# Expert outputs of a mixture of experts: the wait between accumulating transfers taken from an on-chip table, and GpSimd's expert program unrolled

### What is the reference?

```python
x = x + attention(layernorm(x), ctx)           # earlier stages
h = layernorm(x).reshape(2048, 1024)
vals, idx = top_k(softmax(h @ gate_w.T), 2)
vals = vals / vals.sum(-1, keepdims=True)
w = zeros(2048, 16).at[rows, idx].set(vals)
gate_out = (h @ g.T).reshape(2048, 16, 112)
up_out = (h @ u.T).reshape(2048, 16, 112)
out = einsum('bei,hei,be->bh', silu(gate_out) * up_out, d, w)
x = x + out
```

### Which lines change?

The route stage makes one more table, `must`: for each tile the value that the semaphore of the other parity must have reached before its accumulation goes out. Where tile i has the same expert as tile i-1 it is 16 lower, which asks for tile i-3 instead of tile i-1 (tile i-2 is waited for by the copies to y, whose buffer it reads). GpSimd loads this value to a register and waits on it; the first three tiles keep constants. GpSimd's loop is unrolled, and the indirect DMAs take their index column straight from `row` and `token` where a column was copied to a tile of its own before. The spare rows are doubled, and unused slots of odd tiles point to the second half; their zeroing takes two stores.

```diff
--- before.py
+++ after.py
@@ -44,6 +44,7 @@
 WQ_RING = 3
 NE, INTER, TOPK = 16, 112, 2
 SLOTS = P
+STRICT = 3
 NST = (NT * TOPK + NE * (SLOTS - 1)) // SLOTS
 EPS = 1e-5
 NEWTON = 3
@@ -1294,6 +1295,10 @@
         tile_no = sb("tile_no", [P, COLS])
         passed = sb("passed", [P, NST, NE])
         owner = sb("owner", [P, NST])
+        same = sb("same", [P, NST])
+        adds = sb("adds", [P, COLS])
+        odd_spare = sb("odd_spare", [P, COLS])
+        listed_token = sb("listed_token", [P, NST])
         zeros = sb("zeros", [P, D // 4])
         lane = sb("lane", [P, SLOTS])
         spare = sb("spare", [P, 1])
@@ -1336,7 +1341,11 @@
                           allow_small_or_imprecise_dtypes=True).then_inc(consts, 1)
                 pool.iota(spare[:], pattern=[[0, 1]], base=NT, channel_multiplier=1,
                           allow_small_or_imprecise_dtypes=True).then_inc(consts, 1)
-                pool.wait_ge(consts, 6)
+                pool.iota(adds[:], pattern=[[16, COLS // 2], [16, 2]], base=0, channel_multiplier=0,
+                          allow_small_or_imprecise_dtypes=True).then_inc(consts, 1)
+                pool.iota(odd_spare[:], pattern=[[0, COLS // 2], [SLOTS, 2]], base=0, channel_multiplier=0,
+                          allow_small_or_imprecise_dtypes=True).then_inc(consts, 1)
+                pool.wait_ge(consts, 8)
 
                 pool.affine_select(out=before[:], in_=ones[:], compare_op=ALU.is_gt, fill=0.0, base=0,
                                    pattern=[[1, P]], channel_multiplier=-1).then_inc(consts, 1)
@@ -1352,17 +1361,18 @@
 
             @block.sync
             def _(sp):
-                sp.wait_ge(consts, 7)
-                sp.dma_start(keep["rest"].rearrange("p (a n) -> p a n", a=4),
-                             zeros[:].unsqueeze(1).broadcast_to([P, 4, D // 4])).then_inc(zero_out, 16)
+                sp.wait_ge(consts, 9)
+                for i in range(2):
+                    sp.dma_start(keep["rest"][i * SLOTS:(i + 1) * SLOTS, :].rearrange("p (a n) -> p a n", a=4),
+                                 zeros[:].unsqueeze(1).broadcast_to([P, 4, D // 4])).then_inc(zero_out, 16)
                 for e in range(0, NE, 4):
                     sp.dma_start(keep["down"][:, e * D:(e + 4) * D], io["down"][:, e * D:(e + 4) * D]).then_inc(keep["down_in"], 16)
-                sp.wait_ge(zero_out, 16)
+                sp.wait_ge(zero_out, 32)
 
             @block.tensor
             def _(pe):
 
-                pe.wait_ge(consts, 7)
+                pe.wait_ge(consts, 9)
                 pe.wait_ge(mask_done, 1)
                 flat = mask[:].rearrange("p t e -> p (t e)")
                 pe.matmul(ps_r[:].rearrange("p t e -> p (t e)"), before[:], flat, start=True, stop=True)
@@ -1403,7 +1413,7 @@
                     dve.wait_ge(stepped, n[0])
 
                 choose(dve, keep, CHOSEN_EARLY, NTILE)
-                dve.wait_ge(consts, 7)
+                dve.wait_ge(consts, 9)
                 dve.sem_inc(mask_done, 1)
 
                 dve.sem_inc(gap_done, 1)
@@ -1461,10 +1471,16 @@
                 then(dve.tensor_tensor(passed[:], tile_no[:, :NST].unsqueeze(2).broadcast_to([P, NST, NE]),
                                        ends[:].unsqueeze(1).broadcast_to([P, NST, NE]), ALU.is_ge))
                 then(dve.tensor_reduce(owner[:], passed[:], AX.X, ALU.add))
-                then(dve.tensor_scalar(keep["owner"][:], owner[:], float(NE - 1), None, ALU.min))
+                then(dve.tensor_scalar(owner[:], owner[:], float(NE - 1), None, ALU.min))
+                then(dve.tensor_copy(keep["owner"][:], owner[:]))
+                then(dve.memset(same[:, :STRICT], 0.0))
+                then(dve.tensor_tensor(same[:, STRICT:], owner[:, STRICT:], owner[:, STRICT - 1:NST - 1], ALU.is_equal))
+                then(dve.scalar_tensor_tensor(keep["must"][:], same[:], -16.0, adds[:, :NST], ALU.mult, ALU.add))
 
                 dve.wait_ge(hot_used, PARTS)
-                then(dve.tensor_scalar(keep["token"][:], ps_l[:, 0, :NST], spare[:, 0:1], None, ALU.add))
+                then(dve.tensor_scalar(listed_token[:], ps_l[:, 0, :NST], spare[:, 0:1], None, ALU.add))
+                then(dve.scalar_tensor_tensor(same[:], listed_token[:], float(NT), odd_spare[:, :NST], ALU.is_ge, ALU.mult))
+                then(dve.tensor_tensor(keep["token"][:], listed_token[:], same[:], ALU.add))
                 then(dve.tensor_scalar(keep["row"][:], ps_l[:, 0, :NST], spare[:, 0:1], float(NT - 1), ALU.add, ALU.min))
                 then(dve.tensor_copy(keep["weight"][:], ps_l[:, 1, :NST]))
                 then(dve.tensor_tensor(keep["weight"][:], keep["weight"][:], ps_l[:, 2, :NST], ALU.add))
@@ -1481,8 +1497,6 @@
         G = 2 * INTER
         ROWS = 2
         token, row, weight = keep["token"], keep["row"], keep["weight"]
-        row_now = [sb(f"row_now{i}", [P, 1], U32) for i in range(ROWS)]
-        token_now = [sb(f"token_now{i}", [P, 1], U32) for i in range(2)]
         x = [sb(f"x{i}", [P, D]) for i in range(ROWS)]
         x_t = [sb(f"x_t{i}", [P, KC, P]) for i in range(2)]
         gate = [sb(f"gate{i}", [P, INTER]) for i in range(2)]
@@ -1495,7 +1509,7 @@
         ps_g = [ps(f"g{i}", (P, 2, INTER)) for i in range(2)]
         ps_h = [ps(f"h{i}", (INTER, P)) for i in range(2)]
         ps_y = ps("y", (P, D))
-        row_done, token_done, waited = sem("row_done"), sem("token_done"), sem("waited")
+        waited = sem("waited")
         x_in = [sem(f"x_in{i}") for i in range(ROWS)]
         added = [sem(f"added{i}") for i in range(2)]
         x_turned, xt_done, g_ready, gate_done, hidden_done = (
@@ -1519,46 +1533,36 @@
 
             @block.gpsimd
             def _(pool):
-                def fetch(i, par):
-
-                    if not (isinstance(i, int) and i < ROWS):
+                def fetch(i):
+
+                    if i >= ROWS:
                         pool.wait_ge(x_turned, i - ROWS + 1)
-                    pool.tensor_copy(row_now[par][:], row[:, bass.ds(i, 1)]).then_inc(row_done, 1)
-                    pool.wait_ge(row_done, i + 1)
-                    pool.sem_inc(waited, 1)
                     pool.indirect_dma_start(
-                        out=x[par][:], out_offset=None, in_=keep["xn"][:, :],
-                        in_offset=bass.IndirectOffsetOnAxis(ap=row_now[par][:, 0:1], axis=0)).then_inc(x_in[par], 16)
-
-                def add(i, par, first=False):
-
-                    pool.tensor_copy(token_now[par][:], token[:, bass.ds(i, 1)]).then_inc(token_done, 1)
-                    pool.wait_ge(token_done, i + 1)
-                    if not first:
-                        pool.wait_ge(added[1 - par], (i + par) * 8)
+                        out=x[i % ROWS][:], out_offset=None, in_=keep["xn"][:, :],
+                        in_offset=bass.IndirectOffsetOnAxis(ap=row[:, i:i + 1], axis=0)).then_inc(x_in[i % ROWS], 16)
+
+                def add(i):
+
+                    if i >= STRICT:
+                        earlier = pool.value_load(keep["must"][0:1, i:i + 1], min_val=16, max_val=16 * NST)
+                        pool.wait_ge(added[1 - i % 2], earlier)
+                        pool.sem_inc(waited, 1)
+                    elif i:
+                        pool.wait_ge(added[1 - i % 2], (i + i % 2) * 8)
                     pool.wait_ge(y0_done, i + 1)
                     pool.wait_ge(y1_done, i + 1)
-                    pool.sem_inc(waited, 1)
                     pool.indirect_dma_start(
-                        out=out[:, :], out_offset=bass.IndirectOffsetOnAxis(ap=token_now[par][:, 0:1], axis=0),
-                        in_=y[par][:], in_offset=None, compute_op=ALU.add).then_inc(added[par], 16)
+                        out=out[:, :], out_offset=bass.IndirectOffsetOnAxis(ap=token[:, i:i + 1], axis=0),
+                        in_=y[i % 2][:], in_offset=None, compute_op=ALU.add).then_inc(added[i % 2], 16)
 
 
                 AHEAD = ROWS + 1
                 for i in range(AHEAD):
-                    fetch(i, i % ROWS)
-                fetch(AHEAD, AHEAD % ROWS)
-                add(0, 0, True)
-                pairs = (NST - AHEAD - 1) // 2
-                with pool.Fori(0, pairs) as two:
-                    for par in (1, 0):
-                        i = two * 2 + 2 - par
-                        fetch(i + AHEAD, 1 - par)
-                        add(i, par)
-                for i in range(2 * pairs + 1, NST):
+                    fetch(i)
+                for i in range(NST):
                     if i + AHEAD < NST:
-                        fetch(i + AHEAD, (i + AHEAD) % ROWS)
-                    add(i, i % 2)
+                        fetch(i + AHEAD)
+                    add(i)
                 for par in range(2):
                     pool.wait_ge(added[par], 16 * ((NST + 1 - par) // 2))
 
@@ -1740,6 +1744,7 @@
         keep_sb("gu_space", gu_shape, F32)
         keep["logits"] = keep_sb("logits", [P, NTILE, NE], F32)
```

(3 more changed lines are left out.)

### What does the profiler show before the change?

One profiled execution on the slowest core, in us unless ns is written; L12 is line 12 of the kernel. 1 busy time (PEld: TensorE's weight loads), 2 busy tenths in 40 slices (PEclk: granted clock), 3 DMA queues, 4 the chain that ended last, 5 costly groups with the idle time before them and its releaser, 6 DMA issues. The chain is left out here.

```text
span 1283.5 us, 23308 instructions
## 1 busy us (share of the span) xinstructions
PE 1106.5 (86%) x7511; PEld 888.7 (69%) x7512; DVE 715.9 (56%) x1398; ACT 529.1 (41%) x1481; POOL 587.2 (46%) x866
## 2 busy tenths in 40 slices
PE   6887899999668999989998999876489888888883
PEld 5776678888546888878886888665376666666662
DVE  5975767652476788778886888556611111111110
ACT  4311222020366777767775777223322222222221
POOL 6430254353677566655564665200533444444442
PEclk9988899999798999999999999988599999999997
DMA  8332463339729464736564530689746676767674
GB/s 288 121 99 99 149 175 105 113 111 184 192 89 234 95 181 114 184 101 173 136 147 135 142 111 36 229 326 362 198 111 137 144 149 145 149 147 149 145 158 69
DMA packets 90935, 196.81 MB, mean 153 GB/s; under 512 B 8352, under 2 KB 49824, under 8 KB 89248
## 3 DMA queue, kind: packets, MB, share of 16 engines
q1 hardware_dynamic: 77312, 146.37, 39.6%
q0 software_dynamic: 13536, 49.29, 17.9%
HBM read 132.71 MB, written 62.91 MB: 152 GB/s over the span
## 5 line engine op out<-in xcount | busy, mean ns | idle before, releaser
L943 POOL TENSOR_SCALAR a_prob<-a_prob,a_inverse 128x256 f32<-128x256 f32 x512 | 242.0, 494 | 181.9 <-DVE a_inverse L959 181.7
L886 ACT ACTIVATE a_prob<-a_s,a_neg_max 128x256 f32<-128x256 f32 x512 | 236.1, 474 | 57.2 <-DVE a_neg_max L1045 57.1
L1580 PE MATMUL e_g<-gu,e_x_t 128*128 x752 | 154.8, 360 | 11.6 <-issue 9.0
L1580 PEld LDWEIGHTS e_g<-gu,e_x_t 128*128 128x128 f32 x752 | 140.5, 193 | 32.6 <-issue 32.2
L1045 DVE TENSOR_REDUCE a_neg_max<-a_s 128x4 f32<-128x1024 f32 x128 | 153.1, 1196 | 8.3 <-PE a_s L800 8.3
L812 PE MATMUL a_t<-ident,a_prob 128*128 128x128 f32 x1024 | 140.0, 282 | 19.4 <-POOL a_prob L943 19.3
L1542 POOL DMA_INDIRECT out<-e_y,e_token_now x47 | 75.5, 1605 | 164.1 <-DMA out<-e_y,e_token_now 146.5
L812 PEld LDWEIGHTS a_t<-ident,a_prob 128*128 128x128 f32 x1024 | 118.1, 144 | 23.7 <-POOL a_prob L943 22.6
L843 PE MATMUL a_o<-a_w_hi,a_c_hi 128*128 128x512 f32 x256 | 113.8, 444 | 3.8 <-DVE a_x L980 3.8
L1654 DVE COPY e_y<-e_y 128x512 f32<-128x512 f32 x47 | 32.5, 692 | 136.2 <-PE e_y L1596 132.6
L892 ACT COPY a_prob_t<-a_t 128x512 f32<-128x512 f32 x128 | 75.4, 589 | 80.2 <-PE a_t L812 79.9
(11 more groups left out here) (195 smaller groups left out, 2008.0 us busy)
## 6 DMA issues: line engine op xcount, KB each, us to landing
rounded<-q_scr SPq DMA_DIRECT2D x128, 256.0 KB, 5.4
gu<-gu SPq DMA_DIRECT2D x8, 1792.0 KB, 16.6
kv_raw<-ctx_t SPq DMA_DIRECT2D x16, 512.0 KB, 6.5
space<-x SPq DMA_DIRECT2D x16, 512.0 KB, 5.4
q_scr<-q_q_hi SPq DMA_DIRECT2D x32, 256.0 KB, 2.6
q_scr<-q_q_lo SPq DMA_DIRECT2D x32, 256.0 KB, 3.3
rounded<-k_scr SPq DMA_DIRECT2D x32, 256.0 KB, 8.0
a_x<-x SPq DMA_DIRECT2D x8, 1024.0 KB, 6.3
```

What stands on the lines that cost most here:

```text
L886: e = act.activation(prob[:, u % RING, r, :], ps_s[u % 2][:, r, :], ACT.Exp, bias=neg_max[:, u % RING, r:r + 1], accum_out=total[:, u % RI ...
L943: e = pool.tensor_scalar(prob[:, u % RING, r, :], prob[:, u % RING, r, :], inverse[:, u % RING, r:r + 1], 1.0, ALU.mult, ALU.mult)
L1580: mm = pe.matmul(ps_g[par][:].rearrange("p a b -> p (a b)"), x_t[par][:, k, :], gu[:, k, bass.ds(e * G, G)], start=k == 0, stop=k == KC - 1)
```

### How fast was the old version?

| | us |
|---|---|
| Median of 3 runs (lowest to highest) | 1282.06 (1280.45 to 1284.21) |
| Profiled execution, span | 1283.5 |
| First to last accumulating transfer, start | 943.6 to 1272.4 |
| TensorE busy between these two (granted clock 0.98) | 279.6 |
| DMA share between these two | 0.67 |
| GpSimd idle before accumulating transfers, for the one before | 146.5 |

### Did it help?

New time over old: 0.9849, so faster.

| | before | after |
|---|---|---|
| Median of 4 runs (lowest to highest), us | 1283.13 (1280.45 to 1286.3) | 1263.63 (1263.11 to 1266.29) |
| Ratio, 95% interval | | 0.9849 [0.9835, 0.9864] |
| Profiled execution, span, us | 1283.5 | 1264.6 |
| Second products of tile 0, start | 940.15 | 942.21 |
| Second products of tile 46, start | 1261.39 | 1250.15 |

The kernel became 1.5% faster, by 19.5 us; 43 were forecast. The spans split this exactly: the stage's begin came 2.1 us later, the 46 steps between the second products of tile 0 and of tile 46 took 307.9 and not 321.2 us, and the last accumulation followed 3.4 and not 11.0 us behind: 2.1 - 13.3 - 7.7 = -18.9 us.

A forecast was written before the change was run, and what follows sets the result against it. Waiting accumulations bound the kernel; next TensorE or the x loop, at 6.25 us per step. Steps save 37 us, the end up to 7, table and zero store add about 1: minus 43, 1239; predicted 1240 us, range 1227 to 1258.

The forecast's parts named there:

- the chain of accumulations: Expert stage: each accumulating transfer waits for its predecessor, 7.08 us apart; after the change at most 15 of 44 places wait.
- The ends: Stage's start and end: about 1 us added ahead of it, up to 7 us saved at the last accumulation.
- the new table: Ahead of the expert stage: VectorE's new table steps and the second zero store add about 1 us.
- the 6.25 us per step: Expert stage after the change: 45 steps of 6.25 us and a last of 3.0 make 284 us, not 321.2.
- the next limit: Expert stage after the change: TensorE at 5.73 us plus 0.58 every second step, or the x loop at 6.2 us.
- The transposes: TensorE's part of the x loop: 1.1 us over two steps, added to 11.3 us.
- The way from second products to the next transposes: x loop, tile 0 to tile 4: 11.3 us over two steps, shortened as the row copies ahead of fetches vanish.
- strongest rival: Accumulations in flight and fetches slow one another, or GpSimd pays over 2 us a step: 7.3 us, 1290 us; slower 0.04.
- the 7.08 us of the chain: Expert stage before the change: time between two successive accumulations, 6.21 us to landing and the rest reissue.

### Why the prediction had the right sign and twice the right size

**The cause of the gain.** The prediction said that the chain of accumulations, each waiting for the landing of the one before it, set the pace, and that waiting only at a change of expert would take it off the path. That was right. The changed kernel took 1263.6 us; with the same unrolled program, the index taken straight from the tables and the same semaphore increment in it, but each accumulation waiting for its predecessor, the kernel took 1283.5 us, as the kernel before (ratio 0.9991). The kernel before with GpSimd's loop unrolled took 1283.5 us as well (0.9999). So the 20 us come from the relaxed waits, and neither from the unrolling nor from the dropped copies of index columns. The kernel with the index from the tables and all waits has its increment right ahead of the transfer, the changed one has it ahead of the waits for y; where the changed kernel does wait for its predecessor, it goes out 0.89 us behind the landing, against 0.86 there, so the place of the increment makes no difference. The relaxed waits were not the only way to this gain: with every wait kept and the increment left out, the kernel took 1262.5 us.

**The ends.** The prediction gave up to 7 us for the last accumulation, which followed 11.0 us behind the last second products, and took 1 us for the new table. Measured were 7.7 us (it now follows after 3.4 us) and 2.1 us. VectorE's last route step ends 2.4 us later than before (921.93 against 919.53), of which 1.3 us are the table's added steps and 1.1 us were there ahead of them.

**The step that failed is the 6.25 us per step,** the pace at which the tiles were to follow each other after the change. Measured were 6.78 us ((307.9 - 3.0) / 45), and 45 times the difference are 24 us, which is what the forecast of 1240 us lacked. It named the next limit rightly: the loop from transposes through second products, copy of y, accumulation and gather back to transposes, since GpSimd issues the gather only behind the accumulation. With the gather put ahead of the accumulation and nothing else changed, the kernel took 1228.1 us, the step 5.94, and TensorE's waits for x fell from 20.1 to 10.0 us over the stage, 8.4 of which are one wait at its start. The waits at a change of expert are in that kernel too, so they aren't what holds the step at 6.78 us. But the loop was taken as 11.3 us from second products to the next transposes and 1.1 us of transposes, for two steps, and where it set the pace it took 13.4 to 13.9. Two of its terms were mis-sized:

- The transposes were counted as 1.1 us. In 15 places TensorE then stood still for 0.4 to 1.06 us of issue before the second products, 11.7 us in all, so that up to 2.1 us passed from the start of the transposes. The trace of before has no such gap. It isn't TensorE's loop: unrolled, the kernel took 1266.1 us with the gaps in place. It goes with the load of the tile's expert number to a register, which stands behind the wait for x: with both loads at the start of the step the gaps were gone and the kernel took 1255.0 us. Some of the time then stood ahead of the first products (23.2 us of issue), so the load is not free there either. But a late x doesn't bring the gap about. In the changed kernel three of the gaps, the longest among them, follow transposes that did not wait for x:

```profile
1132.21 1.09 PE L1576 MATMUL e_x<-ident,e_x 128*128 128x128 f32 x8
1134.35 1.98 PE L1600 MATMUL e_y<-space,e_hidden_t 112*128 x4 [1.05 <-issue]
```

  In the kernel of 1283.5 us that takes the index from the tables and has each accumulation wait for its predecessor, x was late 36 times and no gap followed, here with x 1.86 us late:

```profile
1204.71 1.09 PE L1573 MATMUL e_x<-ident,e_x 128*128 128x128 f32 x8 [1.86 <-DMA e_x<-xn,kept_row]
1205.64 1.92 PE L1597 MATMUL e_y<-space,e_hidden_t 112*128 x4
```

  What the 15 places share is that the transposes began 2.2 to 3.2 us behind the issue of an accumulation. In that kernel it was at most 1.8 us. With the gathers first there is no gap even at 3.1 us. What makes the load slow there stays open.
- The way from second products to the next transposes was expected to shrink, as the copies ahead of the gathers vanish. The gather did start 1.9 us behind the accumulation and not 2.6, but it took a median of 6.2 and not 5.4 us to land, in the middle of the stage, and this way stayed 11.4 to 11.9 us. The lines of the DMA view, between 1000 and 1240 us, before and after (KB left empty, median us from issue to landing):

```profile
e_x<-xn,e_row_now POOLq DMA_INDIRECT x33, 5.4
```

```profile
e_x<-xn,kept_row POOLq DMA_INDIRECT x35, 6.2
```

A gather behind an accumulation landed about 8 us after that accumulation's issue in both kernels, so starting it 0.7 us sooner gave nothing. This isn't the work of the relaxed waits: with the index taken straight from the tables and every accumulation waiting for its predecessor, gathers took 6.1 us as well, and with the copies kept and the loop unrolled 5.4. Why the landing doesn't move, the runs don't tell.

**The other side.** The prediction's strongest rival had two accumulations in flight slow each other, or GpSimd's register load and unrolled program cost over 2 us per step. Neither is seen at the pace of the changed kernel: accumulations took a median of 6.2 us to land before and after, though 39 of the 47 now shared their flight with another one, and the gather followed its accumulation 1.9 us behind with the register load and without it. With the gathers first the same queue carried a step in 5.94 us at a DMA share of 0.79. At 5.87 us per step, gathers first and TensorE unrolled, landings did lengthen, to 6.5 us for accumulations and 7.0 for gathers.

**What the prediction didn't see.** It took the 7.08 us of the chain as fixed, 6.21 us of landing and "the rest reissue". That rest was worth more than the whole table. With every accumulation still waiting for its predecessor, and copies and increment in place, moving one semaphore increment from behind the wait for the landing to ahead of it brought the unrolled kernel from 1283.5 to 1257.0 us (ratio to the kernel before 0.9799 [0.9764, 0.9835]). The chains show what parts the two: where nothing on GpSimd's queue stands between a landing and the transfer, the transfer starts 0.27 us after it; where the increment or a separate instruction for waiting stands there, 0.03 to 0.04 us of a queue step and 0.75 to 0.80 us follow. So it matters which instruction waits for the landing. Taking out the increment alone, with the index copies kept, left a separate wait for y in the chain, 0.75 us behind it, and 1281.5 us. The Trainium skill, page Perfetto Trace Analysis, section Identifying Dependency Chains, says that an instruction which waits for several engines may have semaphore instructions put ahead of it that carry the additional conditions. The trace of the kernel just named agrees: it has no increment, and its chain still shows a step of 0.03 us on GpSimd's queue, at the line of a wait for y.

### What carries over to other kernels?

Before a chain of dependent transfers is relaxed, split its period into landing and reissue, and see which instruction holds the last wait: the wait that ends last should be the transfer's own, with no increment and no separate wait behind it. Then ask what the same engine issues behind the transfer: here a gather stood behind each accumulation, and putting it ahead was worth 35 us on top of the 19.5, more than the relaxed waits. No run has the gathers first without the relaxed waits. A bound for "what limits next" that is put together from spans of the old kernel can miss gaps that only the new timing brings, as the 11.7 us ahead of the second products here, and a step that starts sooner need not end sooner, as the gathers didn't.

### What did the runs show of the hardware?

- GpSimd started an accumulation 0.27 us after the landing it waited for when nothing on its queue stood between, and 0.78 to 0.89 us after it when an increment or a separate wait did. Over 46 accumulations, copies and increment in both, the period was 6.55 us with the increment ahead of the wait and 7.07 with it behind.
- TensorE stood still for up to 1.06 us between transposes and second products, 11.7 us in all, where the transposes began 2.2 to 3.2 us behind the issue of an accumulation; where they began at most 1.8 us behind one it didn't, with x up to 2.0 us late. Moving the register loads took these gaps away and put 23.2 us of issue ahead of the first products.
- Two accumulations in flight on the software queue landed after a median of 6.2 us, as single ones did, at 6.78 us per step; with the gathers first and TensorE unrolled, at 5.87 us per step, it was 6.5. A gather behind an accumulation landed about 8 us after the accumulation's issue, whether it was issued 1.9 or 2.6 us behind it.
